# Turning a routed low-rank weight table: TensorE transposes replaced by VectorE block transposes and sixteen ScalarE block moves

## Chip, cores and metric

The kernel runs on one core of a Trainium2 chip. The metric is the device time of one execution in microseconds (us). The question is how that time changes between the kernel before and the changed one.

## What is computed

For 8 batches of 256 tokens of width 1024 the reference adds to `x` a mixture-of-experts layer that is applied to a LoRA output of rank 16:

```python
Bx  = einsum('bni,bri->bnr', x, B[ids])            # rank 16
c   = einsum('bnr,bor->bno', Bx, A[ids])           # LoRA output
gate_logits = einsum('bsh,he->bse', c, gate_w)     # 8 experts
top_vals, top_idx = top_k(gate_logits, 2)
w_e = sum over k of softmax(top_vals) * one_hot(top_idx)
out = einsum('bseo,bse->bso', einsum('bsh,eho->bseo', c, expert_w), w_e)
return x + out
```

The kernel never forms the expert outputs token by token. It first computes, for all 8 adapters and all 8 experts, the product M = A x expert_w (rank 16 by 1024 outputs for each adapter and expert). For each token it forms the vector G of 8 experts x 16 ranks = 128 numbers, `G[e, r] = w_e[e] * Bx[r]`. The output is then M of the batch's adapter times G. For that last product TensorE needs G with its 128 numbers on the partitions and the tokens along the free dimension: this is `GT`. Turning G into GT is what the change is about.

## The kernel before

All work is in fp32. Five engine programs run side by side and meet only at semaphores; on each engine the order is that of the program.

**TensorE** runs 16 steps (two blocks of 512 output columns times 8 experts). A step is `experts_product`: 8 products of `A_T` with 1 MB halves of `W_sb` into one of four PSUM banks `ps_P` (line 506). After steps 3 to 10 it adds `BxT_product(b)` for batch b = step - 3 (16 instructions, line 519). In the next step, after the first two products, it runs `Bx_transposes(b)` (line 528), and for the batch before that one `g_transposes` (line 536): two 128x128 transposes of G into the PSUM bank `ps_B`. After steps 10 to 14 it also runs `final(v)` for v = 0 to 4 (line 566, into `ps_X`), which needs the copy `M_now` that ScalarE makes (`M_staged`) and `GT`. The other eleven `final(v)` make up the tail.

**ScalarE**, in step s: copies `BxT` of batch s - 4 out of PSUM (line 264, at once after the step s - 1 of TensorE); copies four blocks of `ps_P` into `M_sb` (`odd_adapters`, 32 or 16 partitions each, lines 141 and 146); copies the two turned halves of G of batch s - 5 to `GT` (`copy_GT`, line 272); computes the exponent of batch s - 4 (`exps`, line 268); and in steps 10 to 14 stages `M_now` (`stage_M`, line 279, with a register load of the adapter's number ahead of it) and issues a store.

**VectorE**, in step s: copies the other four blocks of `ps_P` (`even_adapters`), adds the finished `final` to `x_keep` (line 446), and runs `route(s - 4)`: 17 counted operations from `Bx` (line 384) over the gap of the top two logits (line 397), which releases the exponent, and the sum that waits for the exponent (line 409), to `G` (line 421).

**SyncE** issues the weight and x loads. A weight half waits until the half eight before it has been used (`W_used`).

The order on each engine is written out by hand. `G` and `ps_B` have two buffers each; `GT` holds all 8 batches.

Of the kernel before, what the change touches and what calls it, by code (L numbers as in the profile page):

```python
# [5 lines left out]
P = 128  # L6
# [6 lines left out]
TOP = 2  # L13
LANES8 = 8
DMA = 16
ROUTE_OPS = 17
GAP_OP = 7
WARM_UP = 5
SLOTS = 8
# [8 lines left out]
def adaln_ffn(nc, x_dram, ids, A_dram, B_cols, gate_dram, W_dram, AG_dram, out_dram):  # L28
# [18 lines left out]
    with ExitStack() as ctx:  # L47
        def sb(name, shape, dt=F32):
            return ctx.enter_context(nc.sbuf_tensor(name, shape, dt))
# [40 lines left out]
        hot = sb("hot", [P, J, TOP, E])  # L90
        w_e = sb("w_e", [P, J, E])
        G = [sb(f"G{q}", [P, J, E, R]) for q in range(2)]
        GT = sb("GT", [P, NB, S])

        ps_P = bank("ps_P", [P, BANKS, N])
# [26 lines left out]
        Bx_done = sem("Bx_done")  # L122
        routed = sem("routed")
        exp_done = sem("exp_done")
        GT_done = sem("GT_done")
        GT_copied = sem("GT_copied")
        M_staged = sem("M_staged")
        W_used = sem("W_used")
# [114 lines left out]
        @block.scalar  # L243
        def _(act):
            act.dma_start(gate_sb[:], gate_dram).then_inc(gate_landed, DMA)
            act.dma_start(ids_sb[:], ids.rearrange("(a b) -> a b", a=1).to_broadcast([P, NB])).then_inc(ids_landed, DMA)

            def odd_adapters(pair, part):
                if part is whole:
                    act.wait_ge(W_used, 4 * pair + 4)  # L250
                else:
                    act.wait_ge(odd_rows, 2 * pair + 1)
                    act.wait_ge(even_rows, 2 * pair + 1)
                for j in range(PAIRS):
                    last = part(nc.scalar.copy, pair, j, 1)
                last.then_inc(odd_rows, 1)

            def odd_adapters_after(step):
                if step >= 1:
                    odd_adapters((step - 1) // 2, whole if step % 2 else first_half)  # L260

            def copy_BxT(b):
                act.wait_ge(BxT_done, b * QUADS + QUADS)
                nc.scalar.copy(BxT[:], ps_B[b % 2][:, 0:S]).then_inc(BxT_copied, 1)  # L264

            def exps(b):
                act.wait_ge(routed, b * ROUTE_OPS + GAP_OP)
                nc.scalar.activation(exp_gap[:], gap[:], ACT.Exp).then_inc(exp_done, 1)  # L268

            def copy_GT(b):  # L270
                act.wait_ge(GT_done, b + 1)
                nc.scalar.copy(GT[:, b, :], ps_B[b % 2][:, 0:S]).then_inc(GT_copied, 1)

            def stage_M(v):
                b, blk = v % NB, v // NB
                a = act.value_load(ids_sb[0:1, b:b + 1], min_val=0, max_val=NA - 1)  # L276
                if v >= M_BUFFERS:
                    act.wait_ge(F_done, (v - M_BUFFERS + 1) * FB)
                nc.scalar.copy(M_now[v % M_BUFFERS][:], M_sb[:, bass.ds(a + blk * NA, 1), :].rearrange("p b n -> p (b n)")  # L279
                               ).then_inc(M_staged, 1)  # L280

            act.wait_ge(AG_done, QUADS)
            nc.scalar.copy(AG_parts[:], ps_X[1][:, 0:P]).then_inc(AG_copied, 1)
            act.wait_ge(AG_folded, 1)
            nc.scalar.copy(AG_rows[0:E, :], ps_X[0][0:E, 0:P]).then_inc(AG_rows_copied, 1)
            act.wait_ge(AG_rows_copied, 1)
            act.dma_start(AG_dram, AG_rows[0:E, :]).then_inc(AG_stored, DMA)
            act.wait_ge(AG_stored, DMA)
            act.dma_start(AG_all[:].rearrange("p e n -> p (e n)"),
                          AG_dram.rearrange("(o e) n -> o (e n)", o=1).to_broadcast([P, E * P])).then_inc(AG_landed, DMA)  # L290
            act.wait_ge(ids_landed, DMA)
            for step in range(STEPS):
                b = x_after(step - 1)
                if b is not None:
                    copy_BxT(b)
                odd_adapters_after(step - 1)
                turned = x_after(step - 2)
                if turned is not None:
                    copy_GT(turned)
                if b is not None:  # L300
                    exps(b)
                v = final_after(step)
                if v is not None:
                    if v == 0:
                        act.wait_ge(odd_rows, E)
                        act.wait_ge(even_rows, E)
                    stage_M(v)
                    if v >= 1:
                        act.wait_ge(F_added, v * FB)
                        store(act, v - 1, 0)  # L310

            pair = STEPS // 2 - 1
            act.wait_ge(W_used, 4 * pair + 2)
            for j in range(PAIRS):
                last = whole(nc.scalar.copy, pair, j, 1)
            last.then_inc(odd_rows, 1)
            for v in range(EARLY, NB):
                stage_M(v)
            act.wait_ge(F_added, EARLY * FB)
            store(act, EARLY - 1, 0)  # L320
            act.wait_ge(W_used, 4 * pair + 4)
            for j in range(PAIRS // 2, PAIRS):
                last = whole(nc.scalar.copy, pair, j, 0)
            last.then_inc(last_wholes[1], 1)
            act.wait_ge(odd_rows, 2 * pair + 1)
            for j in range(PAIRS // 2, PAIRS):
                first_half(nc.scalar.copy, pair, j, 1)
            act.wait_ge(last_wholes[1], 1)
            for j in range(PAIRS // 2, PAIRS):
                last = first_half(nc.scalar.copy, pair, j, 0)  # L330
            last.then_inc(odd_rows, 1)
            act.wait_ge(odd_rows, STEPS)
            act.wait_ge(even_rows, STEPS)
            for v in range(NB, 2 * NB):
                stage_M(v)
                if EARLY <= v - 4 < NB:
                    act.wait_ge(F_added, (v - 3) * FB)
                    store(act, v - 4, 0)

        @block.vector  # L340
        def _(dve):
# [27 lines left out]
            def route(b):  # L369
# [50 lines left out]
                for j in range(J):  # L420
                    last = nc.vector.tensor_tensor(G[q][:, j, :, :],
                                                   Bx[q][:, j, 0:R].unsqueeze(1).to_broadcast([P, E, R]),
                                                   w_e[:, j, :].unsqueeze(2).to_broadcast([P, E, R]), ALU.mult)
                step(last)
                assert n[0] == ROUTE_OPS

            def even_adapters(pair, part):
# [60 lines left out]
        def _(pe):  # L488
# [22 lines left out]
            def BxT_product(b):  # L511
                q = b % 2
                pe.wait_ge(BG_staged, b + 1)
                pe.wait_ge(x_landed[b], DMA)
                if b >= 2:
                    pe.wait_ge(GT_copied, b - 1)
                for c in range(C):
                    n = c % QUADS
                    part = nc.tensor.matmul(ps_B[q][n * Q:(n + 1) * Q, 0:S], BG_now[q][:, c, :], x_keep[:, b, c, :],  # L519
                                            start=(c < QUADS), stop=(c >= C - QUADS), tile_position=(0, n * Q))  # L520
                    if c >= C - QUADS:
                        part.then_inc(BxT_done, 1)
# [6 lines left out]
                                               BxT[:, j * P:(j + 1) * P], ident[:])  # L529
                last.then_inc(Bx_done, 1)  # L530

            def g_transposes(b):
                q = b % 2
                pe.wait_ge(routed, b * ROUTE_OPS + ROUTE_OPS)
                for j in range(J):
                    last = nc.tensor.transpose(ps_B[q][:, j * P:(j + 1) * P],  # L536
                                               G[q][:, j, :, :].rearrange("p e r -> p (e r)"), ident[:])
                last.then_inc(GT_done, 1)

            def final(v):  # L540
                b = v % NB
                pe.wait_ge(M_staged, v + 1)
                banks = F_banks(v)
                if v == EARLY:
                    pe.wait_ge(GT_copied, NB)
                if v == EARLY + 2:
                    pe.wait_ge(odd_rows, STEPS - 2)
                    pe.wait_ge(even_rows, STEPS - 2)
# [41 lines left out]
            for step in range(STEPS):  # L590
                if step == 1:
                    pe.wait_ge(A_swapped, 2)
                if step >= BANKS and step % 2 == 0:
                    pe.wait_ge(odd_rows, step - 2)
                    pe.wait_ge(even_rows, step - 2)
                b = x_after(step - 1)
                experts_product(step, 0, 2)
                if b is not None:
                    Bx_transposes(b)
                turned = x_after(step - 2)  # L600
                if turned is not None:
                    g_transposes(turned)
                experts_product(step, 2, K)
                if step == 0:
                    gate_product()
                if step == 1:
                    gate_fold()
                b = x_after(step)
                if b is not None:
                    BxT_product(b)  # L610
                v = final_after(step)
                if v is not None:
                    if v == 0:
                        pe.wait_ge(GT_copied, EARLY)
                    final(v)
            for v in range(EARLY, 2 * NB):
                final(v)
# [30 lines left out]
```

## Time and profile before

| | us |
|---|---|
| median of 3 runs | 165.19 |
| lowest, highest | 165.11, 166.47 |
| the profiled execution, its own time | 166.24 |
| span of the profiled execution | 164.1 |
| busy in it: TensorE products | 157.2 |
| busy in it: VectorE | 92.4 |
| busy in it: ScalarE | 57.0 |

The span is the time from the first to the last instruction in the profile. The profiled execution took 1.05 us more than the median run, and 2.1 us more than its own span.

### The profile page before, as it was taken

What the parts mean: (1) busy time and instruction counts of PE and PEld (TensorE: products, weight loads), DVE (VectorE), ACT (ScalarE), POOL (GpSimd) and SP (SyncE); (2) the same over time, 40 slices, a digit from 0 to 9 for tenths busy, and PEclk for the clock granted to TensorE, in tenths of its full rate; (3) what the DMA queues carried; (4) which work ended last, traced back from release to release, by engine and by line L of the source; (5) the groups of instructions that cost most, each with busy time, mean ns of one, the idle gap of its engine ahead of it and who ended that gap; (6) DMA issues with size and microseconds to landing.
All of it is one profiled execution on the core that took longest, in us unless ns stands there. A gap on an engine that the chain in (4) does not pass through costs nothing.

```text
span 164.1 us, 1817 instructions
## 1 busy us (share of the span) xinstructions
PE 157.2 (96%) x572; PEld 81.9 (50%) x572; DVE 92.4 (56%) x262; ACT 57.0 (35%) x109; POOL 4.2 (3%) x21
## 2 busy tenths in 40 slices
PE   6699999999999999999999999999999999989991
PEld 5244434434353544444443555464646464778880
DVE  0030051516867786777777694795308830699772
ACT  3000001906070615152433434268007572655300
POOL 4000100000000000000000000000000000000000
PEclk9999999999999999999999999999999999999999
DMA  4899999999999999999999999794110303009986
GB/s 106 318 430 413 427 425 416 418 416 427 421 419 421 421 421 415 425 415 429 421 417 417 419 427 393 222 391 194 60 68 0 132 0 128 0 38 403 388 323 256
DMA packets 9816, 52.05 MB, mean 317 GB/s; under 512 B 1352, under 2 KB 1872, under 8 KB 4944
## 3 DMA queue, kind: packets, MB, share of 16 engines
q1 hardware_dynamic: 8208, 47.19, 71.1%
q10 hardware_dynamic: 1600, 4.76, 7.3%
q8 instruction: 4, 0.07, 0.2%
q14 instruction: 4, 0.03, 0.1%
HBM read 43.55 MB, written 8.39 MB: 317 GB/s over the span
## 4 chain that ended last, share of the span: by engine, by line
PE 91%; DVE 3%; DMA 3%; issue 0%; ACT 0%; ACTq 0%; SPq 0%; DVEq 0%
PE ps_P L506 70%; PE ps_X L566 7%; PE ps_B L519 5%; PE ps_P L566 4%; DMA W_sb<-W_dram 3%; PE ps_B L566 2%; DVE M_sb L146 2%; PE ps_B L528 1%; PE ps_B L536 1%; DVE M_sb L141 1%; DVE x_keep L446 0%; ACT M_now L279 0%; PE ps_X L578 0%; ACTq L276 0%; SPq L181 0%
## 5 line engine op out<-in xcount | busy, mean ns | idle before, releaser
L506 PE MATMUL ps_P<-W_sb,A_T 128*128 128x512 f32 x256 | 117.1, 606 | 1.4 <-DMA W_sb<-W_dram 1.4
L506 PEld LDWEIGHTS ps_P<-W_sb,A_T 128*128 128x128 f32 x256 | 47.9, 193 | 56.4 <-issue 55.6
L141 DVE COPY M_sb<-ps_P 32x512 f32<-32x512 f32 x30 | 20.6, 686 | 31.0 <-PE ps_P L506 30.7
L141 ACT COPY M_sb<-ps_P 32x512 f32<-32x512 f32 x34 | 19.6, 577 | 22.9 <-PE ps_P L506 17.4
L146 DVE COPY M_sb<-ps_P 16x512 f32<-16x512 f32 x32 | 22.0, 686 | 5.9 <-ACT M_sb L141 5.3
L146 ACT COPY M_sb<-ps_P 16x512 f32<-16x512 f32 x32 | 18.5, 577 | 2.0 <-DVE x_keep L446 1.6
L566 PE MATMUL ps_X<-GT,M_now 128*128 128x256 f32 x64 | 15.2, 381 | 0.0
L446 DVE TENSOR_TENSOR x_keep<-x_keep,ps_X 128x512 f32<-128x512 f32 x16 | 10.7, 685 | 6.6 <-PE ps_X L566 6.5
L566 PEld LDWEIGHTS ps_X<-GT,M_now 128*128 128x128 f32 x64 | 12.1, 190 | 3.7 <-issue 2.1
L264 ACT COPY BxT<-ps_B 128x256 f32<-128x256 f32 x8 | 3.0, 372 | 29.9 <-PE ps_B L519 29.9
L279 ACT COPY M_now<-M_sb 128x512 f32 x16 | 9.7, 617 | 6.7 <-PE ps_P L566 2.8
L566 PE MATMUL ps_P<-GT,M_now 128*128 128x256 f32 x40 | 9.4, 382 | 0.5 <-ACT M_now L279 0.5
L519 PE MATMUL ps_B<-x_keep,BG_now 128*32 128x256 f32 x128 | 8.6, 385 | 0.0
L566 PEld LDWEIGHTS ps_P<-GT,M_now 128*128 128x128 f32 x40 | 7.5, 190 | 1.8 <-ACT M_now L279 0.9
L519 PEld LDWEIGHTS ps_B<-x_keep,BG_now 128*32 128x32 f32 x128 | 3.3, 109 | 7.4 <-issue 6.1
L387 DVE TENSOR_TENSOR AG_Bx<-AG_all,Bx 128x256 f32<-128x256 f32 x8 | 3.4, 426 | 6.4 <-DVE Bx L384 5.4
L446 DVE TENSOR_TENSOR x_keep<-x_keep,ps_P 128x512 f32<-128x512 f32 x9 | 5.9, 683 | 0.9 <-PE ps_P L566 0.9
L353 DVE COPY A_T<-A_T 128x512 f32<-128x512 f32 x2 | 0.8, 424 | 9.1 <-DMA A_T<-A_dram 9.1
L268 ACT ACTIVATE exp_gap<-gap 128x2 f32<-128x2 f32 x8 | 1.6, 204 | 12.0 <-DVE gap L397 12.0
L566 PE MATMUL ps_B<-GT,M_now 128*128 128x256 f32 x24 | 5.7, 379 | 0.0
L384 DVE TENSOR_REDUCE Bx<-ps_B 128x32 f32<-128x128 f32 x8 | 2.3, 291 | 5.5 <-PE ps_B L528 5.5
L566 PEld LDWEIGHTS ps_B<-GT,M_now 128*128 128x128 f32 x24 | 4.6, 190 | 1.0 <-issue 0.5
(47 smaller groups left out, 55.9 us busy)
## 6 DMA issues: line engine op xcount, KB each, us to landing
W_sb<-W_dram SPq DMA_DIRECT2D x30, 1024.0 KB, 20.1
x_keep<-x_dram SPq DMA_DIRECT2D x8, 1024.0 KB, 25.0
out_dram<-x_keep ACTq DMA_DIRECT2D x8, 512.0 KB, 2.8
out_dram<-x_keep SPq DMA_DIRECT2D x7, 512.0 KB, 2.9
W_sb<-W_dram SPq DMA_DIRECT2D x3, 512.0 KB, 6.7
W_sb<-W_dram SPq DMA_DIRECT2D x2, 256.0 KB, 4.4
BT_sb<-B_cols_dram SPq DMA_DIRECT2D x1, 512.0 KB, 11.9
AG_all<-AG_rows_dram ACTq DMA_DIRECT2D x1, 512.0 KB, 9.0
```

The costliest lines, as they stand in the source:

```text
L141: return copy(M_sb[Q * i:Q * i + Q, blk * NA + 2 * j + odd_adapter, :], ps_P[Q * j:Q * j + Q, n, :])
L146: return copy(M_sb[Q * i:Q * i + R, blk * NA + 2 * j + odd_adapter, :], ps_P[Q * j:Q * j + R, n, :])
L264: nc.scalar.copy(BxT[:], ps_B[b % 2][:, 0:S]).then_inc(BxT_copied, 1)
L279: nc.scalar.copy(M_now[v % M_BUFFERS][:], M_sb[:, bass.ds(a + blk * NA, 1), :].rearrange("p b n -> p (b n)")).then_inc(M_staged, 1)
L384: step(nc.vector.tensor_reduce(Bx[q][:], parts[:, :, 0:R, :], mybir.AxisListType.X, ALU.add))
L387: step(nc.vector.tensor_tensor(AG_Bx[:], AG_all[:, :, bass.ds(a * R, R)].unsqueeze(1) .to_broadcast([P, J, E, R]), Bx[q][:].unsqueeze(2).t ...
L446: nc.vector.tensor_tensor(kept, kept, F_banks(v)[g], ALU.add).then_inc(F_added, 1)
L506: ins = nc.tensor.matmul(ps_P[:, n, :], A_T[step % 2][:, kk, :], W_sb[slot][:, k, :], start=(kk == 0), stop=(kk == K - 1))
L519: part = nc.tensor.matmul(ps_B[q][n * Q:(n + 1) * Q, 0:S], BG_now[q][:, c, :], x_keep[:, b, c, :], start=(c < QUADS), stop=(c >= C - QUADS ...
L528: last = nc.tensor.transpose(ps_B[q][:, BX_AT + j * P:BX_AT + (j + 1) * P], BxT[:, j * P:(j + 1) * P], ident[:])
L536: last = nc.tensor.transpose(ps_B[q][:, j * P:(j + 1) * P], G[q][:, j, :, :].rearrange("p e r -> p (e r)"), ident[:])
L566: last = nc.tensor.matmul(out, M_now[v % M_BUFFERS][:, cc * P:(cc + 1) * P], GT[:, b, :], start=True, stop=True)
```

## The change

TensorE's two transposes of G and ScalarE's one copy of their result go. In their place `route` gets an 18th counted operation: one VectorE transpose of all of G (128 partitions x 256), which turns each 32x32 block in its own place and writes `G_blocks`. ScalarE then puts the blocks where they belong: 16 copies for each batch, each from one group of 32 partitions of `G_blocks` to one group of 32 partitions of `GT`, with 2x32 elements for each partition. Eight of the 16 stand ahead of the next batch's exponent on ScalarE, eight behind it. `BxT_product(b)` no longer waits for the copy of GT of batch b - 2, but for the first routing operation of that batch.

```diff
@@ ROUTE_OPS, MOVES
-ROUTE_OPS = 17
+ROUTE_OPS = 18
+MOVES = 16
@@ scalar
-            def copy_GT(b):
-                act.wait_ge(GT_done, b + 1)
-                nc.scalar.copy(GT[:, b, :], ps_B[b % 2][:, 0:S]).then_inc(GT_copied, 1)
+            def move_G_blocks(b, first_tokens, end_tokens):
+                act.wait_ge(routed, b * ROUTE_OPS + ROUTE_OPS)
+                rows = GT[:, b, :].rearrange("p (j s t) -> p j s t", j=J, s=QUADS)
+                for tokens in range(first_tokens, end_tokens):
+                    for experts in range(QUADS):
+                        nc.scalar.copy(rows[experts * Q:(experts + 1) * Q, :, tokens, :],
+                                       G_blocks[b % 2][tokens * Q:(tokens + 1) * Q, :, experts, :]).then_inc(GT_copied, 1)
...
                 if turned is not None:
-                    copy_GT(turned)
+                    move_G_blocks(turned, 0, QUADS // 2)
                 if b is not None:
                     exps(b)
+                if turned is not None:
+                    move_G_blocks(turned, QUADS // 2, QUADS)
@@ vector, end of route
+                steps_done()
+                if b >= 2:
+                    dve.wait_ge(GT_copied, (b - 1) * MOVES)
+                step(nc.vector.transpose(G_blocks[q][:].rearrange("p j s t -> p (j s t)"),
+                                         G[q][:].rearrange("p j e r -> p (j e r)")))
@@ tensor
                 if b >= 2:
-                    pe.wait_ge(GT_copied, b - 1)
+                    pe.wait_ge(routed, (b - 2) * ROUTE_OPS + 1)
...
-            def g_transposes(b):
-                q = b % 2
-                pe.wait_ge(routed, b * ROUTE_OPS + ROUTE_OPS)
-                for j in range(J):
-                    last = nc.tensor.transpose(ps_B[q][:, j * P:(j + 1) * P],
-                                               G[q][:, j, :, :].rearrange("p e r -> p (e r)"), ident[:])
-                last.then_inc(GT_done, 1)
...
                 if v == EARLY:
-                    pe.wait_ge(GT_copied, NB)
+                    pe.wait_ge(GT_copied, NB * MOVES)
...
-                turned = x_after(step - 2)
-                if turned is not None:
-                    g_transposes(turned)
...
                     if v == 0:
-                        pe.wait_ge(GT_copied, EARLY)
+                        pe.wait_ge(GT_copied, EARLY * MOVES)
```

## Rows read from the trace of the kernel before

**Rows 1.** The page's busy times, share of the span and instructions, one row.

```profile
PE 157.2 (96%) x572; PEld 81.9 (50%) x572; DVE 92.4 (56%) x262; ACT 57.0 (35%) x109; POOL 4.2 (3%) x21
```

**Rows 2.** Busy times by stage, one plain step; ends with granted clock, DMA share, GB/s.

```profile
63.00:71.50 8.50, 8.50 (x37) 3.76 (x37) 5.39 (x24) 3.25 (x7) 0.30 (x1) 1.00 1.02 423
```

**Rows 3.** Chain of waits in order of time: start us, us, what.

```profile
64.91 0.22 PE ps_B L528 x2
65.13 0.22 PE ps_B L536 x2
...
100.65 0.22 PE ps_B L528 x2
...
106.24 1.73 PE ps_X L566 x8
...
145.81 0.63 ACT M_now L279
...
146.48 1.99 PE ps_P L566 x8
```

**Rows 4.** Groups of instructions by line and shape: busy us, mean ns of one, idle.

```profile
L146 ACT COPY M_sb<-ps_P 16x512 f32<-16x512 f32 x32 | 18.5, 577 | 2.0 <-DVE x_keep L446 1.6
...
L279 ACT COPY M_now<-M_sb 128x512 f32 x16 | 9.7, 617 | 6.7 <-PE ps_P L566 2.8 <-issue 1.8 <-DVE x_keep L446 1.4
...
L391 DVE TENSOR_REDUCE logits<-AG_Bx 128x16 f32<-128x256 f32 x8 | 3.4, 420 | 0.3
...
L536 PE MATMUL ps_B<-ident,G 128*128 128x128 f32 x16 | 3.1, 273 | 0.0
```

**Rows 5.** Timeline of ScalarE, one plain step and the next one's start.

```profile
63.14 0.37 ACT L264 COPY BxT<-ps_B 128x256 f32<-128x256 f32 x1 [3.84 <-PE ps_B L519]
63.54 2.34 ACT L146 COPY M_sb<-ps_P 16x512 f32<-16x512 f32 x4
...
67.60 0.20 ACT L268 ACTIVATE exp_gap<-gap 128x2 f32<-128x2 f32 x1 [1.33 <-DVE gap L397]
71.64 0.37 ACT L264 COPY BxT<-ps_B 128x256 f32<-128x256 f32 x1 [3.84 <-PE ps_B L519]
```

**Rows 6.** Timeline of ScalarE where `M_now` is staged early, and a later pair.

```profile
88.65 0.37 ACT L264 COPY BxT<-ps_B 128x256 f32<-128x256 f32 x1 [3.83 <-PE ps_B L519]
88.92 2.34 ACT L141 COPY M_sb<-ps_P 32x512 f32<-32x512 f32 x4
...
103.35 0.20 ACT L268 ACTIVATE exp_gap<-gap 128x2 f32<-128x2 f32 x1 [1.85 <-DVE gap L397]
103.98 0.62 ACT L279 COPY M_now<-M_sb 128x512 f32 x1 [0.43 <-issue]
...
113.58 0.62 ACT L279 COPY M_now<-M_sb 128x512 f32 x1
...
135.17 1.13 ACT L279 COPY M_now<-M_sb 128x512 f32 x2
```

**Rows 7.** Timeline of TensorE's weight loads at the first two early finals.

```profile
96.94 1.16 PEld L566 LDWEIGHTS ps_X<-GT,M_now 128*128 128x128 f32 x6 [0.41 <-issue]
...
105.65 0.19 PEld L566 LDWEIGHTS ps_X<-GT,M_now 128*128 128x128 f32 x1 [0.24 <-issue]
```

**Rows 8.** Timeline of VectorE over two steps, in part.

```profile
65.17 0.29 DVE L384 TENSOR_REDUCE Bx<-ps_B 128x32 f32<-128x128 f32 x1 [1.14 <-PE ps_B L528]
...
68.20 0.15 DVE L409 TENSOR_TENSOR total<-total,exp_gap 128x2 f32<-128x2 f32 x1
...
70.54 2.80 DVE L141 COPY M_sb<-ps_P 32x512 f32<-32x512 f32 x4 [0.83 <-PE ps_P L506]
73.67 0.29 DVE L384 TENSOR_REDUCE Bx<-ps_B 128x32 f32<-128x128 f32 x1 [0.33 <-PE ps_B L528]
```

**Rows 9.** Timeline of SyncE's queue, the two weight issues of step 8.

```profile
41.58 3.76 SPq L172 DMA_DIRECT2D W_sb<-W_dram  x2
```

**Rows 10.** The page's DMA issues: KB of one, median us to landing.

```profile
W_sb<-W_dram SPq DMA_DIRECT2D x30, 1024.0 KB, 20.1
```

More of the change, by code:

```diff
@@ L92, in adaln_ffn @@
         G = [sb(f"G{q}", [P, J, E, R]) for q in range(2)]
+        G_blocks = [sb(f"G_blocks{q}", [P, J, QUADS, Q]) for q in range(2)]
         GT = sb("GT", [P, NB, S])
@@ L124, in adaln_ffn @@
         exp_done = sem("exp_done")
-        GT_done = sem("GT_done")
         GT_copied = sem("GT_copied")
```

## Prediction

> **What bounds the kernel now.** The busy times come first: TensorE is busy for 157.2 of 164.1 us, ScalarE for 57.0, VectorE for 92.4 [rows 1]. A stage table then shows that this is no average over mixed stages: in a plain step TensorE is busy for all of 8.50 us at granted clock 1.00 [rows 2]. The same row has the DMA share full at 423 GB/s, so I asked whether the loads set the pace. They don't: step 8's first weight half is issued at 41.58 [rows 9], the median landing is 20.1 us later [rows 10], so at about 61.7, and step 8 starts to read at about 71.5 (the stage's end in [rows 2]). Nearly 10 us of cover remain, and a gain of under 2 us can't eat it. The chain of waits confirms it: through all of steps 0 to 15 it runs on TensorE, piece behind piece [rows 3], without a wait. So in steps 0 to 15 a nanosecond taken from TensorE's program is a nanosecond of the end, as long as ScalarE and VectorE still deliver in time.
>
> **What is removed.** Each pair of transposes of G stands on that chain with 0.22 us [rows 3]; 16 instructions are 8 pairs [rows 4]. The mean of 273 ns for one overlaps its neighbours, so the chain's 0.22 is the price. The eight sum to 8 x 0.22 = 1.76 us. Nothing on TensorE moves up to refill this. The looser wait of `BxT_product` gains nothing, as no wait was there.
>
> **What VectorE gets.** One 128x256 transpose for each batch plus a wait for G. No row shows a transpose. The nearest are the operations over 256 fp32 elements in SBUF, 420 ns [rows 4]; below it cannot cost less than nothing, above I allow 1.1 us, some four times the element part. I take 0.42 plus 0.04 for the wait, 0.46 us. VectorE has gaps of 0.83 us and 0.33 us in one step, 1.14 us in the other [rows 8], 2.30 for two steps; these shrink by 0.44 as TensorE gets faster. Two transposes take 0.92 of the remaining 1.86, and each single gap chain holds too: 0.46 fits into 0.83 - 0.22 and into 1.14 - 0.22. So it costs nothing. The cover ends at about 0.9 us for one transpose. Its new wait for the moves of batch b - 2 was satisfied nearly a step earlier; behind it stand only the next block copies.
>
> **What ScalarE gets.** Sixteen moves of 32 partitions x 64 elements for one copy of 0.37. The length of one: an SBUF to SBUF copy of 512 elements takes 617 ns, an exponent of 2 elements 200 [rows 4, 5]; that is (617 - 200)/510 = 0.82 ns for an element, so about 0.25, and a few ns less as copies of few partitions run slightly below full-height ones: I take 0.24. The bounds are 0.20 (the exponent) and 0.37 (the full-height `BxT` copy of 256 elements [rows 5]).
>
> The pitch matters as much as the length. Two `M_now` copies of 617 ns take 1.13 us together, so they overlap by 0.10 [rows 6]. Four block copies out of PSUM take 2.34 us [rows 5], which is four times 577 ns [rows 4] plus some 11 ns between each two: no overlap. The difference is where they start. `BxT` at 88.65 is followed after 0.27 us by a block copy to partition group 0, the group `BxT` starts on [rows 6]; at 63.14 the block copy goes to another group and starts after 0.40 us [rows 5], 0.03 after the end. The moves change their destination group each time, so I take no overlap: 0.25 us each, 2.0 us for eight. The Trainium skill, *VectorE: DVE Perf Modes*, section "Two Vector instructions with no wait between them", gives such a rule for VectorE (an instruction whose first input or output starts in another group of 32 partitions than the last is held until all earlier ones finish); these rows say that ScalarE does the same.
>
> Now the deadlines. In a plain step ScalarE's block copies end at 65.88; eight moves end at 67.9; the exponent, ready at 67.60, starts 0.3 late and ends at 68.1. VectorE wants it at 68.20 [rows 5, 8]. Just in time. Eight more moves end at 70.1, and the next `BxT` copy comes at 71.64 - 0.22 = 71.4. ScalarE's room of 3.84 us [rows 5] takes 16 x 0.25 - 0.37 = 3.6 us. So plain steps cost nothing.
>
> Step 10 stages `M_now` for the first early final. From `BxT` at 88.65: copies end at 91.26, eight moves 93.26, exponent 93.47, eight moves 95.5, `M_now` 96.1. TensorE's weight load for it is at 96.94 [rows 7], 96.72 after the gain. In time by 0.6 us. This counts the register load ahead of `M_now` (part of the 0.43 gap at 103.98) as hidden under the moves: behind four queued copies `M_now` at 113.58 follows at once [rows 6]. If it isn't hidden, 0.4 us more.
>
> Step 11 is late. Its exponent starts when VectorE's gap is there, at 103.35, and ends at 103.55; the first eight moves fit ahead of it. Eight moves end at 105.55, `M_now` at 106.17, released at 106.21. TensorE would load this weight at 105.65 - 0.22 = 105.43 and start the final at 106.24 - 0.22 = 106.02 [rows 3, 7] (all measured from the `Bx` transposes at 100.65, which come ahead of the removed pair). A final whose weight came late took 1.99 us instead of 1.73 [rows 3], since the first load isn't hidden. So this one ends at 106.21 + 1.99 = 108.20 instead of 107.75: 0.45 us lost. Step 12 has all 16 moves behind its block copies, which start with the final of step 11 at 106.2 and end at 108.6; the moves end at 112.6, `M_now` at 113.3, and the next final comes at least a plain step, 8.5 us, behind the last, at 114.7 or later. The rest shifts as a whole.
>
> **Sum.** -1.76 + 0.45 = -1.31 us on the profiled execution, 166.24 to 164.93 (span 164.1 to 162.8). That execution is 1.05 us above the median of 165.19; by the same difference the median becomes 163.9 us, 0.8% less.
>
> **Rivals.** (1) *The moves overlap after all*, pitch 0.14. For: full-height copies do by 0.10 [rows 6]. Against: every pair of rows that changes the group. Then `M_now` of step 11 is there at 103.55 + 1.14 + 0.66 = 105.35, ahead of 105.43: the whole 1.76 stays, 163.4. The Trainium skill's page *ScalarE: Activation LUTs*, section "What ACT_TABLE_LOAD costs", says that back-to-back activations overlap by some 93 ns, without exception; by it alone this rival would be the forecast.
>
> (2) *More is exposed*: the register load isn't hidden, or a move takes 0.28. Steps 10 and 11 then lose 0.2 and 0.85 us or so, the exponent's lateness of some 0.3 moves into VectorE's chain, and 0.2 to 0.7 of the gain remains: 164.7. A transpose of 1.1 us ends near there too: 2.28 us in two steps against 1.86 of room builds up about 0.2 a step, over a microsecond with the first steps' share at step 11, on the way to the exponent: about 165.0.
>
> (3) *Slower: ScalarE becomes the bound.* Its step is 0.40 + 2.35 + 0.21 + 16 moves; against 8.28 that breaks at 0.33 us for one. At the upper bound, 0.37, it is over by 0.63 us a step; six steps make 3.8, of which 1.4 are covered (the `BxT` copy ends at 63.51, its transposes are at 64.91 [rows 3, 5]); 2.4 reach TensorE, and the two early `M_now` add 1.2. With 1.76 back: +1.8, 167.0. For it: no row shows a copy with a 2x32 pattern. Against: lengths follow elements in all rows.
>
> (4) *The change saves nothing because TensorE's time is not its own*, for instance loads take it back: 165.2. Against: the 10 us of cover.
>
> One more rule speaks against the change: the Trainium skill, *VectorE: DVE Perf Modes*, "Rules for kernel authors", says to transpose 128x128 on TensorE where a PSUM destination is acceptable. As a rule of cost per transpose the rows agree (0.22 us against some 4.5 us of other engines), but not as a rule for this path, since here only TensorE's time counts.
>
> **How the numbers follow.** Forecast 0.52 (163.6 to 164.3), rival 1 0.20, rival 2 0.16, rival 3 0.07, rival 4 0.05. About 1% is what a measurement can tell from no change, 1.65 us. The full gain of 1.76 lies right behind that bound: I give 0.14 of rival 1 and, for the spread of runs (165.11 to 166.47), 0.12 of the forecast, together 0.26 for faster. Slower is rival 3 and the far end of rival 2, 0.08. The range leaves out rival 3 and the outer ends: 163.2 to 165.3.
>
> **What would show it.** Right: no transposes of G on the chain, 0.22 us less from one `BxT_product` to the next; moves of 0.24 us at a pitch of 0.25; the exponent 0.3 late and VectorE's sum on time; a TensorE wait for `M_now` at the final of step 11 alone, of 0.2 to 0.5 us. Wrong: moves of 0.33 or more, a wait ahead of the `Bx` transposes, a VectorE transpose of 0.9 or more, or a wait at the final of step 10.

## Result and profile after

Each kernel was run 20 times. The changed kernel's median is 164.90 us (164.24 to 165.44), the kernel before's 166.12 us (165.11 to 167.15): ratio 0.9934, 95% interval 0.9917 to 0.9950. Two of the three runs known ahead of the prediction (165.11, 165.19 and 166.47, median 165.19) turned out to be the fastest two of the 20. Later timings of the kernel before gave medians of 165.97, 166.59 and 166.60. The profiled execution of the changed kernel took 164.32 us, its span is 162.3 us (before: 166.24 and 164.1).

Busy times of the changed kernel; against [rows 1] TensorE has 16 instructions and 1.7 us less, ScalarE 120 instructions and 27.8 us more:

```profile
PE 155.5 (96%) x556; PEld 79.4 (49%) x556; DVE 96.3 (59%) x270; ACT 84.8 (52%) x229; POOL 4.2 (3%) x21
```

The two new operations, by line and shape (busy us, mean ns of one, idle us ahead of them):

```profile
L276 ACT COPY GT<-G_blocks 32x64 f32<-32x64 f32 x128 | 31.0, 242 | 3.1
...
L435 DVE STREAM_TRANSPOSE G_blocks<-G 128x256 f32<-128x256 f32 x8 | 3.6, 446 | 0.3
```

Its timeline of ScalarE over a plain step, to be held against [rows 5]. A bracket tells how long the engine was idle ahead of the instruction and what ended that:

```profile
62.01 0.37 ACT L265 COPY BxT<-ps_B 128x256 f32<-128x256 f32 x1 [1.06 <-PE ps_B L531]
62.41 2.34 ACT L147 COPY M_sb<-ps_P 16x512 f32<-16x512 f32 x4
64.77 2.12 ACT L276 COPY GT<-G_blocks 32x64 f32<-32x64 f32 x8
66.91 0.20 ACT L269 ACTIVATE exp_gap<-gap 128x2 f32<-128x2 f32 x1
67.14 2.10 ACT L276 COPY GT<-G_blocks 32x64 f32<-32x64 f32 x8
70.29 0.37 ACT L265 COPY BxT<-ps_B 128x256 f32<-128x256 f32 x1 [1.06 <-PE ps_B L531]
```

A step is now 8.28 us (62.01 to 70.29) where it was 8.50. ScalarE's idle time ahead of `BxT` has shrunk from 3.84 to 1.06 us. Eight moves take 2.12 us: (2.12 - 0.242)/7 = 0.268 from start to start, 0.026 more than one lasts. The exponent starts at once behind them, with no wait left of its own, 4.90 us behind the `BxT` copy's start instead of 4.46.

The chain of waits at step 11 (compare [rows 3]) is the one place in steps 1 to 15 where it leaves TensorE:

```profile
98.65 0.23 PE ps_B L540 x2
...
101.34 0.20 ACT exp_gap L269
...
103.70 0.63 ACT M_now L284
104.32 0.04 issue
104.37 1.99 PE ps_X L570 x8
106.36 0.86 PE ps_P L518 x2
```

A final on time starts 5.37 us behind the start of the `Bx` transposes (before: 106.24 - 100.65 - 0.22), here at 98.65 + 5.37 = 104.02. This one starts at 104.37, held up by `M_now`, and takes 1.99 instead of 1.73: 0.35 + 0.26 = 0.61 us given back.

**Comparing the parts.** A span holds a part that differs from execution to execution: the first loads and step 0. So I take the part of the span from the start of step 1's products on, and call it the rest. The chain has that start for the kernel before:

```profile
15.39 7.07 PE ps_P L506 x16
```

and for the changed kernel in its first, and in its latest profiled execution:

```profile
14.70 7.06 PE ps_P L518 x16
```

```profile
16.01 7.06 PE ps_P L518 x16
```

| profiled execution | span | step 1 starts | rest |
|---|---|---|---|
| before | 164.1 | 15.39 | 148.7 |
| changed, three executions | 162.3, 162.6, 163.6 | 14.70, 15.07, 16.01 | 147.6, 147.5, 147.6 |
| transposes left out | 162.4 | 15.46 | 146.9 |
| `M_now` staged first | 161.9 | 14.99 | 146.9 |
| 8 moves, to test places | 161.5 | 14.56 | 146.9 |
| 20 moves | 163.8 | 14.77 | 149.0 |
| 24 moves | 173.9 | 15.77 | 158.1 |
| 16 behind the exponent | 167.6 | 14.94 | 152.7 |
| 16 ahead of it, two executions | 162.1, 162.0 | 15.11, 15.06 | 147.0, 146.9 |
| two VectorE transposes | 164.2 | 16.53 | 147.7 |
| three VectorE transposes | 167.7 | 15.33 | 152.4 |

The rest of one and the same kernel repeats to 0.1 us (two kernels with more than one profiled execution); the start differs by 1.3 us between executions of the changed kernel. The change makes the rest 148.7 - 147.6 = 1.1 us shorter; 1.76 - 0.61 is 1.15.

### The profile page after: what moved, and what is told of

Read it like the earlier page. It is cut to its first block, busy times and chain, and to the rows that moved or that the text cites. A ratio compares the mean times of both kernels' runs of the same rounds, so it can differ in the third digit from the quotient of the medians.

```text
span 162.3 us, 1919 instructions
## 1 busy us (share of the span) xinstructions
PE 155.5 (96%) x556; PEld 79.4 (49%) x556; DVE 96.3 (59%) x270; ACT 84.8 (52%) x229; POOL 4.2 (3%) x21
## 3 DMA queue, kind: packets, MB, share of 16 engines
q1 hardware_dynamic: 8208, 47.19, 71.4%
## 4 chain that ended last, share of the span: by engine, by line
PE 87%; DVE 4%; DMA 2%; ACT 2%; issue 1%; ACTq 1%; DVEq 1%; SPq 0%
PE ps_P L518 67%; PE ps_X L570 8%; PE ps_B L531 5%; PE ps_P L570 4%; DMA W_sb<-W_dram 2%; PE ps_B L570 2%; DVE M_sb L147 2%; PE ps_B L540 1%; ACT GT L276 1%; DVE M_sb L142 1%; ACT M_now L284 1%; DVE x_keep L458 0%; PE ps_X L582 0%; ACTq L281 0%; DVEq L393 0%
## 5 line engine op out<-in xcount | busy, mean ns | idle before, releaser
L518 PEld LDWEIGHTS ps_P<-W_sb,A_T 128*128 128x128 f32 x256 | 47.3, 192 | 56.9 <-issue 55.0
L276 ACT COPY GT<-G_blocks 32x64 f32<-32x64 f32 x128 | 31.0, 242 | 3.1
```

The costliest lines, as they stand in the source:

```text
L276: nc.scalar.copy(rows[experts * Q:(experts + 1) * Q, :, tokens, :], G_blocks[b % 2][tokens * Q:(tokens + 1) * Q, :, experts, :]).then_inc( ...
L518: ins = nc.tensor.matmul(ps_P[:, n, :], A_T[step % 2][:, kk, :], W_sb[slot][:, k, :], start=(kk == 0), stop=(kk == K - 1))
```

## Experiments

The theory after the result: TensorE's own program is the bound, its 1.76 us are gained, and 0.61 us come back where eight moves stand between step 11's exponent and `M_now`. The main rival: the gain is smaller than 1.76 us for another reason (loads, or ScalarE's sum of work).

**The changed kernel again.**

> The changed kernel itself, timed beside the others of this call. My theory (8 transposes of 0.22 us leave TensorE's path, 0.6 us come back as a late M_now in step 11): span about 1.15 us below the kernel before, ratio 0.993. Rival (the whole 1.76 us is kept, and the rest is spread of the runs): ratio 0.9894.

Measured: 165.11 against 165.97 us, ratio 0.9940 (0.9915 to 0.9966). That is 0.86 us. The interval leaves out 0.9894, the ratio if the whole 1.76 us were kept.

**TensorE's transposes left out, nothing in their place.**

```diff
-                act.wait_ge(GT_done, b + 1)
+                act.wait_ge(routed, b * ROUTE_OPS + ROUTE_OPS)
...
-                turned = x_after(step - 2)
-                if turned is not None:
-                    g_transposes(turned)
```

> The kernel before with the 16 transposes of G left out of TensorE's program and nothing put in their place (ScalarE still copies the bank, so GT holds other numbers). My theory: TensorE's own time is the bound, so all of 8 x 0.22 us = 1.76 is gained, ratio 0.9894, and the final of step 11 does not wait. Rival (the loads or the spread take part of it back): 0.993 or above, as in the changed kernel.

Measured: 164.53 us, ratio 0.9904 (0.9869 to 0.9938), an interval that holds both 0.9894 and 0.993. The rest tells more: 146.9, 1.8 us below the kernel before. The whole price of the transposes is on the path, and the loads take nothing back.

**`M_now` ahead of the second eight moves, in step 11 alone.**

```diff
-                if turned is not None:
+                v = final_after(step)
+                late = v == 1
+                if turned is not None and not late:
                     move_G_blocks(turned, QUADS // 2, QUADS)
-                v = final_after(step)
...
                     stage_M(v)
+                    if late:
+                        move_G_blocks(turned, QUADS // 2, QUADS)
```

> The changed kernel with one change of order on ScalarE in step 11: M_now is staged ahead of the second eight moves. My theory: the late final of step 11 goes, 0.6 us below the changed kernel, ratio to the kernel before 0.9895; M_now of step 11 is there near 102.3 us, its final starts on time at 5.37 us behind the Bx transposes. Rival (ScalarE is short of time as a whole there, so the lateness only moves on to the block copies or to the final of step 12): ratio 0.993, with a wait in step 12.

Chain of waits of this kernel at step 11:

```profile
98.94 0.22 PE ps_B L543 x2
99.16 5.15 PE ps_P L521 x12
104.31 1.73 PE ps_X L573 x8
106.04 1.29 PE ps_P L521 x3
```

The final starts 5.37 us behind the transposes and takes 1.73. ScalarE has `M_now` ready at 102.89. The rest is 146.9, 0.7 below the changed kernel. The times point the same way but don't separate the two: 164.70 us, ratio 0.9922 (0.9892 to 0.9953), and 165.11 beside it. So the order of two pieces of work on ScalarE was worth the 0.6 us, and ScalarE was not short of time there as a whole: the chain stays on TensorE through step 12, whose final takes 1.73 us.

**What holds two moves apart.**

```diff
+                        to, of = ((0, 0), (0, experts), (experts, 0), (experts, (experts + 1) % QUADS))[b % 4]
+                        nc.scalar.copy(slots[to * Q:(to + 1) * Q, experts, :, :],
+                                       G_blocks[b % 2][of * Q:(of + 1) * Q, :, experts, :]).then_inc(GT_copied, 1)
```

> Pitch of the moves by what changes between neighbours. Only 8 moves for each batch (4 on each side of the exponent), to places chosen for this test, so GT is not G turned. Batches 0 and 4: source and destination always partition group 0. Batches 1 and 5: source group changes. Batches 2 and 6: destination group changes. Batches 3 and 7: both change. Theory (a copy that starts in another group of 32 partitions, in or out, is held until the last one ends): 0.14 to 0.15 us from start to start in batches 0 and 4, 0.255 to 0.27 in all others. Rival (copies with a semaphore each, or of 32 partitions, never overlap): 0.26 in all.

Timeline of ScalarE, the four first moves of batches 0, 1, 2 and 3 (source and destination group kept; source changes; destination changes; both change):

```profile
48.07 0.68 ACT L279 COPY GT<-G_blocks 32x64 f32<-32x64 f32 x4
...
56.35 1.05 ACT L279 COPY GT<-G_blocks 32x64 f32<-32x64 f32 x4
...
64.64 1.05 ACT L279 COPY GT<-G_blocks 32x64 f32<-32x64 f32 x4
...
72.92 1.04 ACT L279 COPY GT<-G_blocks 32x64 f32<-32x64 f32 x4
```

With 242 ns each the pitch is (0.68 - 0.242)/3 = 0.146 us where both groups stay, and (1.05 - 0.242)/3 = 0.27 us where either changes. The rival (32 partitions or a semaphore each prevent the overlap) falls. Batch 4 repeats batch 0 (0.68 us), batches 5 and 6 repeat 1 and 2 (1.04 us). The one run took 163.59 us; with four moves behind the exponent instead of eight its rest is 146.9, so no final is late.

**More moves.**

```diff
-MOVES = 16
+MOVES = 24
...
+                for experts in range(4 * (end_tokens - first_tokens) // 2):
+                    nc.scalar.copy(again[experts * Q:(experts + 1) * Q, b % 2, first_tokens, :, :],
+                                   G_blocks[b % 2][0:Q, :, experts, :]).then_inc(GT_copied, 1)
```

(with 20 and 2 in place of 24 and 4 in the other)

> The changed kernel with 20 moves for each batch, 10 on each side of the exponent (two more copies of the same size each, to a spare tile). My theory: a plain step of ScalarE is 3.03 us plus 0.267 for a move, 8.37 against TensorE's 8.285, so the BxT copy falls behind by 0.09 a step and its 1.4 us of cover hold; but M_now of step 10 comes 1.6 us later and M_now of step 11 0.5 us later, which costs 1.4 and 0.5 more: 1.9 us above the changed kernel, ratio to the kernel before 1.005. Rival (only the moves' sum against the step counts, no deadline inside it): within 0.3 us of the changed kernel.

Measured: 166.52 against 166.59 us, ratio 1.0020 (0.9988 to 1.0052); the rest is 149.0, 1.4 above the changed kernel where I expected 1.9. Timeline of TensorE at the two early finals and, below it, the chain there:

```profile
95.92 1.97 PE L574 MATMUL ps_X<-GT,M_now 128*128 128x256 f32 x8 [0.84 <-ACT M_now L288]
...
105.86 1.99 PE L574 MATMUL ps_X<-GT,M_now 128*128 128x256 f32 x8 [0.88 <-ACT M_now L288]
```

```profile
95.92 1.97 PE ps_X L574 x8
...
99.61 0.23 PE ps_B L544 x2
...
105.86 1.99 PE ps_X L574 x8
```

Both early finals now wait for `M_now`. Step 11's starts 6.25 us behind the transposes instead of 5.37: 0.88 + 0.26 = 1.14 us lost, 0.53 more than in the changed kernel. The remaining 0.9 is step 10's: 0.84 of wait and 0.05 of length, as that final takes 1.92 when it is on time. Deadlines inside the step count, not only the sum. Part of the miss is the `BxT` copy, which comes every 8.32 us and not every 8.37.

> The changed kernel with 24 moves for each batch, 12 on each side. My theory: ScalarE is over TensorE's step by 1.08 us; after 1.4 us of cover TensorE waits ahead of the Bx transposes, about 4 us by step 10, then 3.5 us for M_now of step 10, 1.7 for that of step 11 and 1.2 for that of step 12; with 1.76 gained about 8.7 us above the kernel before, some 175 us. Rival (the move is cheaper where the queue is full): below 170 us.

Measured: one run, 175.84 us; rest 158.1, 9.4 us above the kernel before where 8.7 was expected. Below stand a stage table over one step's length (stretch, its length, then busy us of PE, PEld, DVE, ACT and POOL with their instructions, granted clock, DMA share, GB/s), the waits of TensorE's weight loads (us in total, times, longest), and TensorE at the final of step 10:

```profile
62.00:71.40 9.40, 8.55 (x38) 3.48 (x37) 6.81 (x25) 8.71 (x31) 0.36 (x1) 1.00 1.01 418
```

```profile
PEld ps_B L544 <- ACT BxT L266: 7.4, 5, 1.7
```

```profile
103.31 3.36 PE L574 MATMUL ps_X<-GT,M_now 128*128 128x256 f32 x8 [2.88 <-ACT M_now L288]
```

The `BxT` copies follow each other every 9.38 us; 3.03 + 24 x 0.267 = 9.44. ScalarE is busy for 8.71 us of this step and TensorE for 8.55, and TensorE waits for `BxT`: here ScalarE sets TensorE's step, by the sum that the prediction's third rival had. The expectation had no term for the 1.4 us by which the final of step 10 is longer than in the run with 20 moves.

**Where the moves stand.**

```diff
-                if turned is not None:
-                    move_G_blocks(turned, 0, QUADS // 2)
                 if b is not None:
                     exps(b)
                 if turned is not None:
-                    move_G_blocks(turned, QUADS // 2, QUADS)
+                    move_G_blocks(turned, 0, QUADS)
```

> The changed kernel with all 16 moves behind the exponent. My theory: the exponent is on time, but 16 moves behind it end 8.96 us from the BxT copy's start, 0.68 late for the next BxT copy; this does not add up from step to step, since the exponent's time hangs on VectorE, and 1.4 us of cover take it. M_now of step 10 is late, 1.7 us, and that of step 11 2.1 us later than in the changed kernel, 2.7 in all: with 1.76 gained 2.6 us above the kernel before, ratio 1.016. Rival (the lateness adds up in each step): 4 us more.

Measured: 169.87 us, ratio 1.0242 (1.0178 to 1.0305), above the 1.016 expected. In the plain steps the chain stays on TensorE, so the lateness doesn't add up, as expected. Step 10's final waits 1.43 us for `M_now` (1.7 expected). Chain and stage table at step 11:

```profile
100.36 0.23 PE ps_B L538 x2
...
107.42 0.63 ACT M_now L284
...
108.09 3.51 PE ps_X L568 x8
```

```profile
105.70:108.10 2.40, 0.05 (x2) 0.01 (x1) 2.29 (x4) 2.21 (x9) 0.00 (x0) 0.93 0.97 287
108.10:111.60 3.50, 3.50 (x9) 2.87 (x10) 1.15 (x2) 3.34 (x9) 0.00 (x0) 0.56 0.92 321
111.60:118.40 6.80, 6.80 (x17) 2.97 (x17) 3.43 (x5) 6.34 (x18) 0.00 (x0) 1.00 0.24 98
```

The final's start is 2.36 us late; with the 0.26 for the weight load that is no longer hidden this makes 2.62, and the sum had 2.7. But it then takes 3.51 us instead of 1.99: after 2.35 us of idle TensorE the granted clock is 0.56 over the next 3.5 us. These 1.5 us account for the miss: the rest is 4.0 us above the kernel before where 2.6 was expected.

All 16 ahead of the exponent, the mirror edit (`move_G_blocks(turned, 0, QUADS)` ahead of `exps(b)`, nothing behind it):

> The changed kernel with all 16 moves ahead of the exponent. My theory: the exponent ends 2.4 us later in each plain step and VectorE runs 2.2 us late, but nobody on TensorE waits for it before step 11; M_now of step 10 is as early as in the changed kernel; in step 11 the exponent comes later and only M_now stands behind it, near the same time as now: ratio to the kernel before 0.993 to 0.996, about as the changed kernel. Rival (the exponent on time is what the split of eight and eight buys, VectorE's lateness reaches TensorE through the block copies): 1.005 or more.

Measured: 164.17 us, ratio 0.9892 (0.9829 to 0.9955), better than expected. Timeline of ScalarE in steps 10 and 11, and the chain at step 11:

```profile
89.79 4.23 ACT L276 COPY GT<-G_blocks 32x64 f32<-32x64 f32 x16
94.05 0.20 ACT L269 ACTIVATE exp_gap<-gap 128x2 f32<-128x2 f32 x1
94.30 0.62 ACT L284 COPY M_now<-M_sb 128x512 f32 x1
...
98.08 4.23 ACT L276 COPY GT<-G_blocks 32x64 f32<-32x64 f32 x16
102.60 0.20 ACT L269 ACTIVATE exp_gap<-gap 128x2 f32<-128x2 f32 x1 [0.30 <-DVE gap L402]
103.52 0.62 ACT L284 COPY M_now<-M_sb 128x512 f32 x1 [0.71 <-issue]
```

```profile
99.06 0.22 PE ps_B L538 x2
99.28 5.15 PE ps_P L516 x12
104.43 1.75 PE ps_X L568 x8
```

The exponent ends 2.1 us later in the plain steps (7.2 us behind the `BxT` copy's start instead of 5.1), and TensorE doesn't wait for it: the final of step 11 is on time, 5.37 us behind its transposes. `M_now` comes at 104.14, 5.08 us behind the transposes, against 5.67 in the changed kernel. I had taken it for about equal, with VectorE later in step 11 than it is: the exponent waits only 0.30 us for it. Timed again:

> All 16 moves ahead of the exponent, timed again in more rounds beside the changed kernel. My theory: no final waits for M_now, so all of 1.76 us stays gained: 147.0 us from the start of step 1, ratio to the kernel before 0.9894, and 0.6 us below the changed kernel. Rival (the good time before was the spread of the runs): the same as the changed kernel, 0.993.

> The changed kernel again, as the mark for the run beside it: ratio 0.993.

Measured: all ahead 164.10 us, ratio 0.9882 (0.9837 to 0.9927); the changed kernel 165.29 us, ratio 0.9919 (0.9885 to 0.9952); before 166.60. The intervals overlap, so the times alone don't separate the two versions; the parts behind the start of step 1 do, 146.9 and 147.0 against 147.5 to 147.6. This order, like the one with `M_now` first, keeps all of the gain.

**VectorE's cover.**

```diff
-ROUTE_OPS = 18
+ROUTE_OPS = 19
...
-                step(nc.vector.transpose(G_blocks[q][:].rearrange("p j s t -> p (j s t)"),
-                                         G[q][:].rearrange("p j e r -> p (j e r)")))
+                for turn in range(2):
+                    if turn:
+                        steps_done()
+                    step(nc.vector.transpose(G_blocks[q][:].rearrange("p j s t -> p (j s t)"),
+                                             G[q][:].rearrange("p j e r -> p (j e r)")))
```

(with 20 and `range(3)` in the other)

> The changed kernel with the VectorE transpose of each batch made twice, one behind the other. My theory: VectorE then has 0.49 us more work a step against 0.35 us of gap, falls behind by 0.14 a step, 0.7 by step 10; the gap of 1.0 us ahead of step 11's Bx takes most of it, so M_now of step 11 comes 0.2 us later: from the start of step 1 to the end 147.8 us, where the changed kernel has 147.6. Rival (VectorE's gaps are no cover, as its chain sets the exponent): each 0.49 shows, 150 us or more.

Measured: one run, 166.24 us; rest 147.7 (147.8 expected). The 0.1 us to the changed kernel's 147.6 is within what the rest repeats to. TensorE at the final of step 11:

```profile
106.32 1.99 PE L573 MATMUL ps_X<-GT,M_now 128*128 128x256 f32 x8 [0.34 <-ACT M_now L284]
```

It waits 0.34 us for `M_now`, as in the changed kernel (0.34 and 0.35). The 0.2 us more that the theory had for this wait did not come.

> The same with three transposes for each batch. My theory: VectorE falls behind by 0.63 us a step, 3.2 by step 10; the exponent there and M_now behind it come late, 2.7 us of wait, and some more in step 11: 151 us from the start of step 1 to the end. Rival (VectorE is off the path whatever it does): within 0.5 us of the changed kernel's 147.6.

Measured: one run, 169.89 us; rest 152.4 (151 expected). Chain and stage table at step 10, whose `M_now` waits for a late exponent:

```profile
98.70 3.63 PE ps_X L573 x8
```

```profile
94.50:98.60 4.10, 1.78 (x18) 0.42 (x16) 3.68 (x21) 2.76 (x11) 0.00 (x0) 1.00 1.01 420
98.60:102.30 3.70, 3.60 (x9) 2.97 (x10) 3.59 (x7) 3.57 (x10) 0.00 (x0) 0.54 0.96 401
```

Again the clock is what was not in the sum: 3.63 instead of the 1.97 of a late final in this place. With two transposes VectorE costs TensorE nothing that can be measured here, with three it does.

## Why the prediction came out as it did

**The step that failed is the last one of the sum**: "That execution is 1.05 us above the median of 165.19; by the same difference the median becomes 163.9 us". Against 165.19 a fall of 1.29 us was forecast, and 164.90 lies only 0.29 below it. But 165.19 was the middle of three runs, and the median of 20 is 166.12: the profiled execution, 166.24, had been a typical one, and the median of three was the exception. The sum without this last step was 166.24 - 1.31 = 164.93 us. That this is the measured 164.90 almost to the digit is in part luck: the sum is 0.16 us too good, and the three comparisons of medians gave 1.22, 0.86 and 1.31 us. The changed kernel's own executions show where such a difference comes from (a start of step 1 between 14.70 and 16.01 us, a constant rest); for the kernel before only one execution was profiled, so for its runs this is inferred. Held against the right median the forecast would read 0.8% of gain, 0.66% was measured. As given, 163.9 against 166.12 would be 2.2 us, nearly twice the gain that came.

**The range** held the time, 163.2 to 165.3 with 164.90, but only since rivals of less gain lay above the forecast.

**What bounds the kernel** was right: leaving out the transposes shortens the rest by 1.8 us. **The removed part**, 1.76, was right.

**The transpose**: 0.42 taken, 0.446 measured, and hidden. The limit of its cover, "about 0.9 us for one transpose", was not too high: two with their waits, 0.97 us a step, cost nothing measurable, and three, 1.45, cost 4.8 us.

**The moves**: 0.24 taken, 0.242 measured. No overlap was right, and the experiment on groups shows its cause. The pitch was 0.25 in the sum and is 0.267; the sum had the 11 ns between the copies out of PSUM, the moves have some 26. Eight of them make 0.14 us. One sum on the way was wrong without harm: "room of 3.84 us" less 3.6 would leave 0.24 ahead of the next `BxT`, but it leaves out the 1.33 us ahead of the exponent, in which half the moves fit. By the prediction's own walk (70.1 to 71.4) 1.3 were left, and 1.06 were measured. The exponent came 0.44 us late where 0.3 was said; VectorE's sum followed it 0.07 us later than before, and nothing waited for that.

**The late final**: right in its place (step 11 alone), in its form (1.99 instead of 1.73) and in the steps that are in time. Its size was 0.45 and is 0.61: 0.14 of the 0.16 are the pitch of the eight moves, the term of the sum that was too small. So the net on the path is -1.15 for -1.31.

**Rival 1** (overlap, all of the gain) is out for this kernel as written. The rule of the Trainium skill, *ScalarE: Activation LUTs*, section "What ACT_TABLE_LOAD costs", of some 93 ns of overlap holds for these copies where both groups stay (242 - 146 = 96 ns here) and not otherwise. **Rival 2** wasn't needed: the register load was hidden under the moves. **Rival 3** has the right sum; it needs some 20 moves of 0.267, or 0.33 for each of 16. With 20 moves, where the copies follow each other without a gap, the step of ScalarE is 8.32 us against TensorE's 8.28. **Rival 4** is out by the run with the transposes left out. The chances for faster by over 1% (0.26) and slower (0.08) lay on cases that did not come; the outcome is within 1%.

## What to carry to other kernels

Where one engine has no gap, work taken off it is worth its full price on the chain, and what comes back is found by walking each deadline of the engine that takes the work over, not by its busy share: here ScalarE was at 52%, and one copy behind eight others cost a third of the gain. Let the piece that the full engine waits for stand first, and put the filler where its lateness has cover. Add the change to a time of the same execution that was profiled, and distrust a median of three runs when the profiled run lies 0.6% off: split the span into a part that repeats and a part that does not.

## What was unexpected of the hardware

TensorE's granted clock. In the run with all moves behind the exponent an idle time of 2.35 us left 0.56 over the following 3.5 us, which is near the lower of its two levels, 1.2 of 2.4 GHz; eight products took 3.51 us instead of 1.99. With three VectorE transposes it was 0.54 and 3.63 us behind an idle time of 2.42, and with 24 moves 0.58 and 3.36 us behind 2.88. An idle time of 1.43 us in the first of these kernels left the clock at 1.00 and the products at 1.97. In these three runs the late operand thus cost 1.4 to 1.7 us more than its lateness.

ScalarE holds a copy of 32x64 elements back when its source or its destination starts in another group of 32 partitions than the last one's: 0.27 against 0.146 us from start to start.
